# First attention: another order within a step, and the crossed rope product as one operation

### Which function is being tuned?

```python
q = rope((hs @ Wq.T).reshape(B, T, H, DK)).transpose(0, 2, 1, 3)
k = rope((hs @ Wk.T).reshape(B, T, H, DK)).transpose(0, 2, 1, 3)
v = (hs @ Wv.T).reshape(B, T, H, DV).transpose(0, 2, 1, 3)
s = hs @ Ws1.T @ Ws2.T + bs2
s = jnp.clip(s, -CLAMP, CLAMP).reshape(B, T, H, M).transpose(0, 2, 1, 3)
z = jax.lax.cumlogsumexp(s, axis=2)
es = jnp.exp(s)
enz = jnp.exp(-z)
A = jnp.einsum('bhtd,bhjd->bhtj', q, k) * scale
A = jnp.where(mask, A, 0.0)
ok = enz * jnp.einsum('bhtj,bhjm->bhtm', A, es)
qv = jax.nn.softmax(ok, axis=-1)
W2 = jnp.einsum('bhtm,bhjm->bhtj', qv * enz, es)
W2 = jnp.where(mask, W2, 0.0)
o = jnp.einsum('bhtj,bhjd->bhtd', W2, v)
g = (hs @ Wg.T).reshape(B, T, H, DV)
o_n = o * jax.lax.rsqrt(jnp.mean(o * o, axis=-1, keepdims=True) + EPS) * g_norm_weight
o_g = o_n * (g * jax.nn.sigmoid(g))
return o_g.reshape(B, T, H * DV) @ Wo.T
```

### What was edited?

Six things change, all within the first attention:

- ScalarE squares o in the step that makes it (`late`), at the end of its list ahead of the copy of the turned qv, and no longer at the start of the next step; GpSimd's root follows in the same way.
- VectorE gates o right behind the clip, ahead of the mask of the scores and the rope of q.
- TensorE turns es behind the scores, ahead of the k projection, and no longer behind the sums of the slots. It waits there for es itself; the turn of o waits for the copy of the turned es, and the turn of qv waits for the residual sum. ScalarE copies the turned es right behind the exponent.
- VectorE adds the output projection behind qv, and no longer ahead of it.
- VectorE adds the two halves of the rope of k at the end of its list, and takes the products of the rope of k behind the slot products (`ok`).
- The crossed rope product is one operation over both halves of the bank, read in swapped order, where it was two.

```diff
--- before.py
+++ after.py
@@ -507,8 +507,9 @@
                     mm(S[:, 1, :], g.upper[:], e[:, 1, :], start=False, stop=True).then_inc(sums_out, 1)
 
                 def turn_es():
+                    pe.wait_ge(es_ready, m + 1)
                     wait(pe, qvT_kept, n)
-                    wait(pe, y_added, n - 1)
+                    wait(pe, y_added, n - 2)
                     for t in range(TPB):
                         last = tr(T[:, t * P:(t + 1) * P], es[m % 2][:, t].rearrange("p u m -> p (u m)"), g.ident[:])
                     last.then_inc(esT_out, 1)
@@ -543,6 +544,7 @@
                 def turn_qv():
                     pe.wait_ge(qv_ready, n + 1)
                     pe.wait_ge(esT_kept, m + 1 if front else n + 1)
+                    wait(pe, y_added, n - 1)
                     for t in range(TPB):
                         last = tr(T[:, t * P:(t + 1) * P], qv[:, t].rearrange("p u m -> p (u m)"), g.ident[:])
                     last.then_inc(qvT_out, 1)
@@ -573,7 +575,10 @@
                 def turn_o():
                     pe.wait_ge(og_ready, n - 1)
                     wait(pe, y_added, n - 2)
-                    pe.wait_ge(qvT_kept, min(n, rounds))
+                    if front:
+                        pe.wait_ge(esT_kept, m + 1)
+                    else:
+                        pe.wait_ge(qvT_kept, min(n, rounds))
                     for u in two:
                         for t in range(TPB):
                             i = u * TPB + t
@@ -595,6 +600,7 @@
                 if mid:
                     scores()
                 if front:
+                    turn_es()
                     project_k()
                 if last_:
                     turn_o()
@@ -606,7 +612,6 @@
                     project_out()
                 if front:
                     sum_slots()
-                    turn_es()
                 if late:
                     weights2()
                 if front:
@@ -639,8 +644,7 @@
                 def rope_parts(i, bank, ready):
                     dve.wait_ge(ready, m + 1)
                     st.mark(V.tensor_tensor(turned[i][:], bank[:], cos[:], ALU.mult))
-                    st.mark(V.tensor_tensor(crossed[i][:, 0, :], bank[:, 1, :], sin[:, 0, :], ALU.mult))
-                    return st.mark(V.tensor_tensor(crossed[i][:, 1, :], bank[:, 0, :], sin[:, 1, :], ALU.mult))
+                    return st.mark(V.tensor_tensor(crossed[i][:], bank[:, ::-1, :], sin[:], ALU.mult))
 
                 def rope_sum(i, out, parts, roped):
                     st.wait(parts)
@@ -701,29 +705,27 @@
 
                 if front:
                     clip()
-                    q_parts = rope_parts(0, Q, q_out)
+                if last_:
+                    gate_o()
                 if mid:
                     mask_scores()
                 if front:
-                    rope_sum(0, qT, q_parts, q_roped)
-                if last_:
-                    gate_o()
-                if front:
-                    k_parts = rope_parts(1, K, k_out)
+                    rope_sum(0, qT, rope_parts(0, Q, q_out), q_roped)
                 if mid:
                     ok()
                 if front:
-                    rope_sum(1, kT, k_parts, k_roped)
+                    k_parts = rope_parts(1, K, k_out)
                     gate(0)
+                if mid:
+                    qv_()
                 if last_:
                     add()
-                if mid:
-                    qv_()
                 if late:
                     mask_w2()
                 if front:
                     enz_()
                     gate(1)
+                    rope_sum(1, kT, k_parts, k_roped)
                 if front and 0 <= m and m + 2 < BATCH:
                     split_x(m + 2)
 
@@ -744,7 +746,7 @@
                 m = n + 1
 
                 def squares():
-                    r = n - 2
+                    r = n - 1
                     act.wait_ge(o_out, r + 1)
                     wait(act, rstd_ready, r)
                     for u in two:
@@ -787,10 +789,9 @@
                     wait(act, w2_out, n - 1)
                     F(qvT[n % 2][:], T, ACT.Copy).then_inc(qvT_kept, 1)
 
-                if last_:
-                    squares()
                 if front:
                     exp_slots()
+                    keep_esT()
                 if last_:
                     keep_ogT()
                 if front:
@@ -798,9 +799,9 @@
                 if mid:
                     softmax()
                 if front:
-                    keep_esT()
-                if front:
                     keep_vg(1)
+                if late:
+                    squares()
                 if mid:
                     keep_qvT()
                 if front and m + 2 < BATCH:
```

### What does the profiler show before the change?

The page is one execution under the profiler, slowest core; times in us unless marked ns, Lnnn a source line. Parts: engine busy times, 40 slices in busy tenths (PEclk is TensorE's granted clock), DMA queues, the critical chain, the costliest instruction groups (busy, mean ns, idle before and its releaser), DMA issues. The chain is left out here.

```text
span 4860.8 us, 73741 instructions
## 1 busy us (share of the span) xinstructions
PE 3983.4 (82%) x26062; PEld 3397.9 (70%) x26062; DVE 2617.9 (54%) x5856; ACT 1399.8 (29%) x4217; POOL 1254.5 (26%) x1748
## 2 busy tenths in 40 slices
PE   7999999993665999999579999977676859998685
PEld 5778878783543888888268888866554548887354
DVE  6777677774655555544735455456254344444632
ACT  2333333332333222222422222224211224443132
POOL 1111111101231333333023333333204720000075
PEclk9999999996877999999789999988888979999798
DMA  1000000000001000000010000010045930000497
GB/s 57 10 9 9 9 10 9 6 1 26 26 10 44 16 30 30 30 30 30 15 40 31 30 30 30 30 41 1 9 126 158 221 93 1 1 1 23 130 244 175
DMA packets 148533, 221.78 MB, mean 46 GB/s; under 512 B 25978, under 2 KB 102458, under 8 KB 147531
## 3 DMA queue, kind: packets, MB, share of 16 engines
q1 hardware_dynamic: 123434, 177.86, 11.4%
q0 software_dynamic: 24864, 40.91, 4.5%
HBM read 182.22 MB, written 36.50 MB: 45 GB/s over the span
## 5 line engine op out<-in xcount | busy, mean ns | idle before, releaser
L1557 PE MATMUL ssm_pBC<-ssm_x_inner_high,ssm_w_bc_high 128*128 128x256 f32 x2304 | 704.8, 306 | 37.6 <-POOL ssm_w_bc_low L1503 37.6
L1557 PE MATMUL ssm_pBC<-ssm_x_inner_high,ssm_w_bc_low 128*128 128x256 f32 x2304 | 645.1, 280 | 0.0
L1557 PE MATMUL ssm_pBC<-ssm_x_inner_low,ssm_w_bc_high 128*128 128x256 f32 x2304 | 645.0, 280 | 0.0
L1557 PEld LDWEIGHTS ssm_pBC<-ssm_x_inner_high,ssm_w_bc_high 128*128 128x128 f32 x2304 | 435.2, 189 | 51.5 <-issue 37.8
L1557 PEld LDWEIGHTS ssm_pBC<-ssm_x_inner_low,ssm_w_bc_high 128*128 128x128 f32 x2304 | 436.4, 189 | 2.4
L1557 PEld LDWEIGHTS ssm_pBC<-ssm_x_inner_high,ssm_w_bc_low 128*128 128x128 f32 x2304 | 434.2, 188 | 0.0
L1511 POOL TENSOR_TENSOR ssm_inv<-ssm_ssq_bounded,ssm_minus_half 128x8 f32<-128x8 f32 x96 | 158.1, 1647 | 760.8 <-DVE ssm_ssq_bounded L1728 760.6
L830 POOL TENSOR_TENSOR attn_a_oss_eps<-attn_a_oss,attn_a_eps_o 128x4 f32<-128x4 f32 x64 | 12.7, 199 | 945.3 <-ACT attn_a_sqo L752 945.3
L1503 POOL TENSOR_TENSOR ssm_w_bc_low<-ssm_w_bc,ssm_w_bc_high 128x1024 fp32r<-128x1024 f32 x78 | 186.4, 2391 | 186.5 <-ACT ssm_w_bc_high L1674 186.5
L1691 ACT ACTIVATE ssm_zth<-ssm_zt 128x256 f32<-128x256 f32 x96 | 40.0, 417 | 648.5 <-DVE ssm_zt L1765 648.5
L2327 POOL DMA_INDIRECT x_rows<-moe_exp_out,moe_token_of_slot x128 | 203.1, 1586 | 72.4 <-issue 34.7
(11 more groups left out here) (519 smaller groups left out, 11703.8 us busy)
## 6 DMA issues: line engine op xcount, KB each, us to landing
moe_w<-in_w13T SPq DMA_DIRECT2D x128, 352.0 KB, 4.2
ssm_w_bc<-in_xw_bc SPq DMA_DIRECT2D x78, 512.0 KB, 5.0
moe_w<-in_w2T SPq DMA_DIRECT2D x128, 192.0 KB, 5.0
attn_a_w_stage<-in_w_qkvg SPq DMA_DIRECT2D x56, 128.0 KB, 2.2
xn_rows<-moe_first_xn SPq DMA_DIRECT2D x2, 2560.0 KB, 9.6
x_rows<-moe_route_zero_rows SPq DMA_DIRECT2D x2, 2176.0 KB, 8.9
x_rows<-all_x SPq DMA_DIRECT2D x2, 2048.0 KB, 8.9
all_x<-x_rows SPq DMA_DIRECT2D x8, 512.0 KB, 7.0
```

The source lines that it names most:

```text
L1557: last = mm(pBC[q][:, h, :], ws[w_part][:, k, h, :], xm[x_part][:, k, ds((m % HB) * SEQ, SEQ)], start=(k + h + w_part + x_part == 0), stop ...
```

### How fast was the old version?

| what | value |
|---|---|
| time, median of 3 runs | 4869.32 us (4866.17 to 4872.04) |
| the profiled execution's own time | 4862.51 us |
| its span in the profile | 4860.8 us |
| busy in 400 to 600 us (first attention), TensorE | 184.79 of 200 us |
| the same, VectorE | 141.14 of 200 us |
| the same, ScalarE | 63.53 of 200 us |
| the same, GpSimd | 27.36 of 200 us |
| granted TensorE clock there | 1.00 |

### What was predicted before the run?

TensorE was taken to bound the first attention, at 16.86 us a step. Waits removed, 1.28 us, less a new 0.36 us, gave 0.92 us over some 63 steps, 58 us: 4869 to 4811 us, range 4790 to 4842 us.

### Did it help?

The edit saved 1.6% of the run time.

The changed kernel takes 4793.77 us (median of 4 runs, 4789.43 to 4794.6) against 4868.43 us before: a ratio of 0.9844, 95% interval 0.9827 to 0.9861, so 74.7 us less. The profiled execution's span fell from 4860.8 to 4787.7 us. The whole difference lies in the first attention: its last group of products of o began at 1136.3 us into the span and now begins at 1063.0 us, 73.3 us earlier. From there to the end of the span the six profiled executions of this document, whose code is the same there, took between 3717 and 3728 us; so a few microseconds of a whole time are scatter.

A forecast was written before the change was run, and what follows sets the result against it.

The forecast's parts named there:

- The gated output lies ready about 2 us before TensorE asks for it: First attention: with squares, root and gating started once o is there, gated output is ready about 2 us before TensorE's turn.
- Both waits go, 1.28 us a step: TensorE's waits per first-attention step, 1.08 us for gated output before turning o, 0.20 us for residual sum before es, vanish.
- A wait of 0.36 us ahead of the product with w2 comes back: Residual sum and w2 mask follow qv on VectorE, ready after 5.20 us against TensorE's 4.84 us: 0.36 us wait.
- VectorE's tail could make the scores of the next step wait: Late mask, reciprocal, second gate and k sum delay slot and next scores; 0.4 us more a step: 4895 us; slower 0.05.
- The crossed product lies off the path: Rope in the first attention: the single crossed product spares VectorE work off TensorE's bounding path; no gain counted.
- Later stages stay as they were: Stages behind the first attention: claimed unchanged, with no gain or loss counted.

### Why was the prediction right, and where its sum was off?

The main cause of the gain: TensorE sets the length of a step in the first attention, and it stood still in every step, first for the gated output and then, ahead of the turn of es, for the residual sum. The change took both waits away: 58.3 and 10.8 us of idle TensorE in 100 to 1000 us became none. It also put the turn of es where it costs less: with its wait it had taken 0.61 us of the step, and in its new place it takes 0.19 us. A step fell from 16.86 to 15.11 us. With the squares and the gating alone moved up, the kernel took 4817.16 us, 50.2 us less than the 4867.32 us of before in the same comparison; with all but that, 4828.58 us, 38.7 us less. Both together make 4793.77 us, 74.7 us less than the kernel before.

The forecast was 4811 us with 4790 to 4842 us as the range. The direction, the engine, and the two waits were right, and the time fell inside the range, but part of that is luck: errors of opposite sign, 51.7 us and 37.0 us, nearly met.

- *The gated output lies ready about 2 us before TensorE asks for it.* Right: it was 1.89 us.
- *Both waits go, 1.28 us a step.* Right in kind and too small. I took 1.08 and 0.20 us from the idle time of TensorE's matmuls, which counts only from the modelled end of the last matmul. By the starts, from the k projection to the turn of o there were 2.77 us before and 1.50 us after, 1.27 us less. From the sums of the slots to weights2 there were 1.37 us, and 0.76 us once the turn of es was gone from there, while in its new place it costs 0.19 us. With 0.05 us at the turn of o itself, the step lost 1.74 us. The weight loads in the old trace came nearer: they stood idle 1.29 and 0.37 us ahead of the same two turns, 1.66 us together.
- *A wait of 0.36 us ahead of the product with w2 comes back.* Wrong; it did not come. I had put the end of qv at its old distance from the start of the output projection, 3.48 us. But in the old order VectorE did the residual sum first, and qv's reciprocal stood behind it. With the sum moved away, qv ended 516.49 - 513.33 = 3.16 us behind the start of the projection, and neighbouring VectorE operations overlapped by some 0.08 us in the records where I had allowed 0.07 us for hand-over. The mask ended 0.22 us ahead of its use. So the net gain was 1.74 us a step, not 0.92: 63 x 0.82 = 51.7 us that the forecast lacked.
- *Missing: what the move did to GpSimd's other work.* GpSimd makes the root of the squares and then splits a chunk of the next pair's weights, in that order. Before the change the split ended at 507.02 + 0.72 = 507.74 us in a step whose successor's q projection began some 13 us later. After it, the root waits for squares at the end of TensorE's step, and the split behind it ends at 508.26 us, 2.92 us after the step's q projection wants to start. That matters only where a pair of heads begins, 7 times: 21.0 us of waiting and 10.7 us of lower clock. With the split placed ahead of the root, and nothing else changed, the kernel took 4759.14 us, 34.6 us less than the changed kernel, and TensorE never waited for split weights. Those weights had long been loaded: a chunk split at 537.32 us had been called for at 508.29 us, and such loads landed 2.2 us after their issue. It was the root ahead of it in GpSimd's list, whose squares came late (12.70 us of idle GpSimd ahead of it), that held the split back. The Trainium skill, "PSUM — Partial Sum Buffer", section "Engine vs sequencer instructions", says that the queues of ScalarE, VectorE and GpSimd are strictly first in, first out. This trace agrees: the split started only behind the root.
- *VectorE's tail could make the scores of the next step wait.* This, named as the strongest way to lose, did not come: in 100 to 1000 us TensorE's matmuls never waited for VectorE, and its weight loads ahead of the slot scores stood idle 0.17 us a step, as before.
- *The crossed product lies off the path.* Right. With two operations again the kernel took 4790.29 us, the same within the intervals.
- *Later stages stay as they were.* Right: the last products of o began 73.3 us earlier, and the whole span fell by 73.1 us. Agreement to 0.2 us is closer than can be expected: the part behind those products took up to 7 us less or 4 us more than before in the other profiled executions, with the same code.

As a sum: 58.0 us forecast, plus 51.7 us (the larger step), less 31.7 us (the changes of pairs), less 5.3 us (first and last steps) is 72.7 us.

### What carries over to other kernels?

When a part moves within one engine's list, look at everything that stands behind it in the lists of the engines that feed on it: a root that waits later holds back a split that has nothing to do with it, and that cost 34.6 of a possible 109.3 us until two calls changed places. Read a stall from the starts of the bounding engine's neighbouring parts, before against the best case, not from the idle time of one row. When an operation is moved away from ahead of another, the other moves up too; take its time from what it waits for and not from where it stood.

### What did the runs show of the hardware?

In the kernel before, TensorE stood still 1.1 us in every step and the granted clock stayed at 1.00 all the way (830.86 of 900 us busy in 100 to 1000 us). In the changed kernel, single waits of 3.0 us were followed by a stretch at the 1.2 GHz level in five of seven cases, and in the other two, of the same length, by none (those steps took 18.17 and 18.16 us, the wait and no more). In three of the five the first matmul behind the wait already ran at the lower level (0.55 us, against 0.35 to 0.36 us in the others); in two the clock fell within 1.2 us of the restart. A lower clock added 1.5 to 2.5 us to a wait of 3.0 us. With the gating alone moved up, waits of the same length were followed by the lower level in all seven cases; with two crossed products, in five of seven. The Trainium skill, "TensorE: Matmul & The Clock Gate", section "HAM oscillation — how this bites in real kernels", describes a kernel in which TensorE waits for a DMA, is throttled again, and starts its next stretch of matmuls cold. This trace, where the wait is for GpSimd, agrees in three cases of seven; in two the clock fell a little later, and in two not at all.

With the split ahead of the root, TensorE's matmuls show busy for 900.00 of 900 us at clock 1.00. That is no proof that only less work can shorten the step of 15.11 us: the ends of matmuls are modelled, and weight loads still stood idle 0.17 us a step, for VectorE's reciprocal ahead of the slot scores. On VectorE, reading the two halves of a PSUM bank in swapped order within one operation cost 680 ns for 512 columns, no more than the 681 ns of the product with the cosine in straight order.
